# Scores of a normed attention layer on quarters of TensorE's rows in four banks, a third slot at a layer border, and values in memory of their own

**Profile.** The page is one execution under the profiler, slowest core; times in us unless marked ns, Lnnn a source line. Parts: engine busy times, 40 slices in busy tenths (PEclk is TensorE's granted clock), DMA queues, the critical chain, the costliest instruction groups (busy, mean ns, idle before and its releaser), DMA issues.

```text
span 406.9 us, 7412 instructions
## 1 busy us (share of the span) xinstructions
PE 396.3 (97%) x2894; PEld 308.4 (76%) x2894; DVE 337.1 (83%) x460; ACT 252.8 (62%) x430; POOL 232.1 (57%) x228
## 2 busy tenths in 40 slices
PE   8999999999999998998999999999999999999997
PEld 5778866767666666694887767687599779999997
DVE  5868898989787898997799999898589888889830
ACT  4866855545664687968685966455757556355732
POOL 0475987799985365255434665460895455424640
PEclk9999999999999999999999999999999999999999
DMA  8521110000000000022300100003110000000000
GB/s 270 150 66 41 54 53 1 0 2 0 2 1 2 0 2 0 2 78 56 103 26 2 40 16 0 2 0 104 46 35 0 2 0 2 27 0 14 15 28 26
DMA packets 8683, 12.87 MB, mean 32 GB/s; under 512 B 943, under 2 KB 3452, under 8 KB 8649
## 3 DMA queue, kind: packets, MB, share of 16 engines
q1 hardware_dynamic: 8472, 12.02, 10.0%
q10 hardware_dynamic: 176, 0.39, 0.3%
HBM read 11.35 MB, written 1.05 MB: 30 GB/s over the span
## 4 chain that ended last, share of the span: by engine, by line
PE 89%; DVE 5%; ACT 4%; issue 1%; DVEq 0%
PE ps L651 20%; PE ps L714 17%; PE ps L665 16%; PE ps L510 9%; PE ps L734 9%; PE ps L619 5%; PE ps L538 3%; PE ps L590 2%; PE ps L683 2%; DVE mx L1006 2%; DVE prob L1017 2%; PE ps L556 1%; ACT pT L834 1%; PE ps L446 1%; PE ps L566 1%
## 5 line engine op out<-in xcount | busy, mean ns | idle before, releaser
L1017 DVE TENSOR_TENSOR prob<-ps,mx 128x539 f32<-128x539 f32 (+2 forms) x128 | 96.3, 795 | 6.4
L1006 DVE TENSOR_REDUCE mx<-ps 128x16 f32<-128x1232 f32 x64 | 92.1, 1439 | 10.2 <-PE ps L619 8.6
L834 ACT COPY pT<-ps 128x512 f32<-128x512 f32 x128 | 68.8, 591 | 46.5 <-PE ps L665 45.0
L1164 POOL TENSOR_TENSOR prob<-prob,rec 128x1024 f32<-128x1024 f32 x48 | 91.9, 1914 | 0.0
L714 PE MATMUL ps<-pT,vw 128*128 128x512 f32 (+1 forms) x160 | 74.9, 596 | 0.8 <-ACT pT L840 0.8
L850 ACT ACTIVATE prob<-prob 128x1232 f32<-128x1232 f32 x48 | 59.2, 1241 | 22.4 <-DVE prob L1017 22.4
L665 PE MATMUL ps<-vectors_sb,prob 128*128 128x128 f32 (+1 forms) x544 | 71.1, 274 | 0.7 <-ACT pT L834 0.6
L665 PEld LDWEIGHTS ps<-vectors_sb,prob 128*128 128x128 f32 (+1 forms) x544 | 60.3, 140 | 9.9 <-issue 6.8
L1162 POOL TENSOR_TENSOR rest<-prob,rec 128x208 f32<-128x208 f32 x48 | 26.6, 554 | 71.8 <-DVE rec L1035 68.3
L1146 POOL TENSOR_TENSOR pairs<-prob 128x608 f32<-128x608 f32 x32 | 41.0, 1281 | 40.4 <-ACT prob L850 23.1
L651 PE MATMUL ps<-m_hi,xT_hi 128*128 128x512 f32 x144 | 57.3, 398 | 1.0 <-DVE prob L1017 1.0
(11 more groups left out here) (128 smaller groups left out, 672.6 us busy)
## 6 DMA issues: line engine op xcount, KB each, us to landing
w_sb<-in_w SPq DMA_DIRECT2D x36, 256.0 KB, 2.7
xT<-in_x SPq DMA_DIRECT2D x4, 256.0 KB, 5.5
out_x<-out_sb SPq DMA_DIRECT2D x7, 128.0 KB, 1.8
ctx_sb<-in_ctx ACTq DMA_DIRECT2D x1, 308.0 KB
w_sb<-in_w SPq DMA_DIRECT2D x2, 128.0 KB, 2.2
vectors_sb<-in_vectors SPq DMA_DIRECT2D x1, 205.5 KB, 5.1
out_x<-out_sb SPq DMA_DIRECT2D x2, 64.0 KB, 1.6
pT<-in_ranks ACTq DMA_DIRECT2D x1, 70.1 KB
```

What stands on the lines that cost most here:

```text
L834: last = nc.scalar.copy(to[:, 4 * i:4 * i + 4], ps[:, bank + i].rearrange("p (c n) -> p c n", n=P))
L1006: nc.vector.tensor_reduce(to, by_heads, AX.X, ALU.max).then_inc(s_max, 1)
L1017: nc.vector.tensor_tensor(by_head(prob[:, t % RING])[:, heads], scores_, mx[:, t % RING, heads].unsqueeze(2).to_broadcast([P, number, KEYS ...
L1164: nc.gpsimd.tensor_tensor(middle, middle, by_two.to_broadcast([P, PAIRS, 2, HALF]), ALU.mult).then_inc(s_prob, 1)
```

**Starting point.**

| what | value |
|---|---|
| median of three runs | 408.65 us |
| the profiled execution | 408.69 us |
| its span in the profile | 406.9 us |
| TensorE (PE) busy | 396.3 us, 97% |
| VectorE (DVE) busy | 337.1 us, 83% |
| ScalarE (ACT) busy | 252.8 us, 62% |
| GpSimd (POOL) busy | 232.1 us, 57% |
| granted TensorE clock | 1.00 |
| TensorE's share of the chain that ended last | 89% |

**Task.**

```python
# layers 0, 2, 3
logits = jnp.einsum('bhqd,bhkd->bhqk', x @ Wq, ctx @ Wk) * scale + col_bias
x = jnp.einsum('bhqk,bhkd->bhqd', softmax(logits), ctx @ Wv) @ Wo + bo + x
# layer 1
q = (rmsnorm(x, norm_w) @ wq)            # (B, T, 16, 8)
k, v = cond @ wk, cond @ wv              # 4 groups of 8
scores = jnp.einsum('btgrd,bsgd->bgrts', qg, k) * scale
x = x + jnp.einsum('bgrts,bsgd->btgrd', softmax(scores), v) @ wo
```

**Change tried.** From tile 8 of layer 1 on, each of the three passes of a tile's scores is four matmuls, one for each 32 rows of TensorE, of 308 columns, into banks 0, 1, 2 and 3. The gathering bank moves from 7 to 3, the slots to banks 4 to 7 (with banks 0 and 1 as a third slot before the first scores and again from layer 1's last scores to layer 2's first). Layer 1's group outputs, before in the gathering bank and in three steps, take a slot and are one step. Layer 0's values go to places of the products' memory that layer 0 leaves free. Layer 0's first scores wait for the high parts only, and for the low parts at their third pass; x is loaded and awaited in two parts; two pieces of the first weights are split by GpSimd instead of VectorE; the bias is built later. The lists of steps are written anew for all engines.

```diff
-SETUP_BANK, OUT_BANK = 2, 7
+SETUP_BANK, OUT_BANK = 2, 3
+QUARTERS_FROM = TILES // 2
-SPLIT_BY_VECTOR = [(0, "wk", i) for i in range(4)]
+SPLIT_BY_VECTOR = [(0, "wk", i) for i in range(2)]
...
-free_banks = [0, 3, 5]
+free_banks = [6, 0, 4]
 for step in TENSOR:
     if step[0] == "scores" and 0 in free_banks:
         free_banks.remove(0)
+        THIRD_SLOT[step] = LAST_USE[0]
+    if step == ("scores", NORMED, TILES - 1):
+        free_banks.append(0)
+        LAST_USE[0] = (*step, 0)
...
+        value_places = [m_[:, BATCH] for m_ in (m_first, m_second)]
+        def values_of(l, c, number):
+            if l == 0:
+                return value_places[c // (PAIRS // 2)][:, c % (PAIRS // 2) * BK:(c % (PAIRS // 2) + number) * BK]
+            return spare[:, c * BK:(c + number) * BK]
...
                 if n == WRING - 1:
-                    for b in range(BATCH):
-                        sp.dma_start(xT[:, b], x[b]).then_inc(s_x, 16)
+                    sp.dma_start(xT[:, 0], x[0]).then_inc(s_first_x, 16)
+                elif WRING <= n < WRING + BATCH - 1:
+                    sp.dma_start(xT[:, n - WRING + 1], x[n - WRING + 1]).then_inc(s_x, 16)
...
+                if t >= QUARTERS_FROM:
+                    if t == QUARTERS_FROM:
+                        pe.wait_ge(s_resid, nth("residual", l - 1, BATCH - 1))
+                    for step in range(3):
+                        for group in range(GROUPS):
+                            mm = product(step, slice(P // GROUPS * group, P // GROUPS * (group + 1)), group, 0, group % 2 * GK, GK)
+                            if step == 2:
+                                mm.then_inc(s_scores if group == GROUPS - 1 else s_quarters, 1)
+                    return
...
+                if ("scores", l, t) in THIRD_SLOT:
+                    released(THIRD_SLOT["scores", l, t])
...
+                if l == 0 and t == 0:
+
+                    pe.wait_ge(s_act, BY_ACT["m", l, PAIRS - 1, 0])
+                    for step, (x_, m_) in enumerate(((hi, flat_hi), (lo, flat_hi), (hi, flat_lo))):
+                        if step == 2:
+                            pe.wait_ge(s_dve, BY_DVE["m", l, PAIRS - 1, 0])
...
-            def group_outputs(l, n):
+            def group_outputs(l, b):
+
+                bank = take("o", l, b)
+                pe.wait_ge(s_act, max(BY_ACT["turn", l, 2 * (TPB * b + TPB) - 1, 0], BY_ACT["vw", l, b, 0]))
+                for c in range(3):
+                    for group in range(GROUPS):
...
+                    if l == NORMED + 1 and b == 0:
+
+                        pe.wait_ge(s_shift, 2 * (NORMED + 1) * TILES)
...
+                if l == NORMED and t >= QUARTERS_FROM:
+                    dve.wait_ge(s_quarters, (GROUPS - 1) * (t - QUARTERS_FROM + 1))
+                    by_heads = ps[:, 0:GROUPS, 0:GK].rearrange("p g (h k) -> p g h k", k=KEYS)
+                    halves = [by_heads[:, 0:2], by_heads[:, 2:4]]
```

More of the change, by code:

```diff
@@ L116 @@
 TENSOR_ORDER = """
[L117 to L118 removed]
+ctx0.0 marks0.0 k0.0 k0.1 k0.2 k0.3 m0.0 m0.1 m0.2 m0.3 m0.4 m0.5 m0.6 m0.7 scores0.0 v0.0 v0.1 scores0.1 v0.2 v0.3
+scores0.2 others0.0 vw0.0 scores0.3 turn0.0 vw0.1 vw0.2 scores0.4 turn0.1 turn0.2 vw0.3 turned0.0 scores0.5 turn0.3
 v1.0 turn0.4 k1.0 turn0.5 scores0.6 turn0.6 turn0.7 out0.0 scores0.7 out0.1 out0.2 turn0.8 turn0.9 scores0.8 out0.3
[L120 removed]
@@ L121 @@
[L121 to L130, removed]
@@ L141 @@
[L141 to L144, removed]
+out0.4 out0.5 scores0.9 turn0.10 turn0.11 out0.6 turn0.12 turn0.13 scores0.10 turn0.14 turn0.15 out0.7 turn0.16
@@ new lines @@
+scores0.11 out0.8 turn0.17 out0.9 sums1.0 out0.10 scores0.12 out0.11 out0.12 out0.13 scores0.13 turn0.18 turn0.19
+out0.14 newx0.0 turn0.20 scores0.14 turn0.21 turn0.22 turn0.23 out0.15 scores0.15 turn0.24 sums1.1 out0.16 out0.17
+out0.18 scores1.0 turn0.25 out0.19 out0.20 turn0.26 scores1.1 turn0.27 out0.21 out0.22 turn0.28 turn0.29 scores1.2
+out0.23 newx0.1 turn0.30 scores1.3 turn0.31 turn1.0 out0.24 out0.25 out0.26 scores1.4 turn1.1 turn1.2 out0.27 vw1.0
+scores1.5 turn1.3 turn1.4 vw1.1 out0.28 out0.29 scores1.6 turn1.5 newx0.2 sums1.2 out0.30 out0.31 scores1.7 turn1.6
@@ new lines @@
+turn1.7 turn1.8 recs1.0 scores1.8 turn1.9 turn1.10 o1.0 scores1.9 turn1.11 turn1.12 newx0.3 proj1.0 scores1.10
+turn1.13 turn1.14 turn1.15 turn1.16 turn1.17 scores1.11 turn1.18 vw1.2 recs1.1 sums1.3 scores1.12 o1.1 vw1.3
+scores1.13 turn1.19 turn1.20 turn1.21 proj1.1 turn1.22 scores1.14 turn1.23 turn1.24 k2.0 k2.1 scores1.15 k2.2 k2.3
+recs1.2 m2.0 m2.1 m2.2 m2.3 m2.4 m2.5 m2.6 m2.7 o1.2 turn1.25 turn1.26 scores2.0 turn1.27 turn1.28 v2.0 turn1.29
+scores2.1 turn1.30 v2.1 recs1.3 scores2.2 v2.2 v2.3 proj1.2 scores2.3 turn1.31 turn2.0 others2.0 scores2.4 turn2.1
@@ new lines @@
+o1.3 turn2.2 scores2.5 turn2.3 turn2.4 vw2.0 proj1.3 scores2.6 turn2.5 turn2.6 vw2.1 vw2.2 scores2.7 turn2.7 vw2.3
+turned2.0 out2.0 scores2.8 out2.1 turn2.8 turn2.9 out2.2 out2.3 scores2.9 turn2.10 out2.4 turn2.11 out2.5 out2.6
+scores2.10 turn2.12 turn2.13 out2.7 turn2.14 scores2.11 turn2.15 turn2.16 out2.8 out2.9 turn2.17 turn2.18 scores2.12
+out2.10 out2.11 out2.12 scores2.13 out2.13 turn2.19 out2.14 turn2.20 out2.15 turn2.21 scores2.14 turn2.22 k3.0 k3.1
+scores2.15 turn2.23 k3.2 k3.3 out2.16 turn2.24 m3.0 out2.17 out2.18 m3.1 m3.2 out2.19 out2.20 m3.3 m3.4 out2.21
@@ new lines @@
+out2.22 m3.5 m3.6 out2.23 m3.7 v3.0 scores3.0 turn2.25 turn2.26 v3.1 v3.2 scores3.1 turn2.27 turn2.28 v3.3 rows3.0
+scores3.2 turn2.29 turn2.30 others3.0 turn2.31 scores3.3 out2.24 out2.25 out2.26 turn3.0 scores3.4 turn3.1 turn3.2
+out2.27 out2.28 scores3.5 out2.29 turn3.3 out2.30 out2.31 turn3.4 turned3.0 scores3.6 turn3.5 turn3.6 vw3.0 vw3.1
+scores3.7 turn3.7 turn3.8 out3.0 out3.1 scores3.8 turn3.9 out3.2 out3.3 turn3.10 scores3.9 turn3.11 vw3.2 vw3.3 out3.4
+out3.5 out3.6 out3.7 scores3.10 out3.8 turn3.12 turn3.13 out3.9 rows3.1 scores3.11 turn3.14 turn3.15 out3.10 out3.11
@@ L145 @@
+scores3.12 turn3.16 turn3.17 out3.12 out3.13 turn3.18 scores3.13 turn3.19 out3.14 out3.15 turn3.20 turn3.21 scores3.14
+turn3.22 out3.16 rows3.2 out3.17 out3.18 out3.19 scores3.15 rows3.3 out3.20 turn3.23 turn3.24 turn3.25 out3.21
+turn3.26 out3.22 out3.23 turn3.27 turn3.28 out3.24 out3.25 out3.26 out3.27 turn3.29 turn3.30 turn3.31 out3.28 out3.29
+out3.30 out3.31
 """
 SCALAR_ORDER = """
-split0.wk0 ctx0.0 split0.wk1 split0.wk2 split0.wk3 split0.wq0 k0.0 x0.0 k0.1 x0.1 k0.2 x0.2 m0.0 split0.wq1 k0.3 m0.1
@@ L168 @@
-exp3.11 exp3.12 vw3.2 exp3.13 vw3.3 turn3.20 turn3.21 turn3.22 exp3.14 turn3.23 turn3.24 rows3.2 exp3.15 turn3.25
-turn3.26 turn3.27 turn3.28 turn3.29 turn3.30 turn3.31 rows3.3
+split0.wk0 ctx0.0 split0.wk1 split0.wk2 split0.wk3 k0.0 k0.1 x0.0 split0.wq0 k0.2 split0.wq1 split0.wv0 k0.3 m0.0 m0.1
+m0.2 m0.3 m0.4 split0.wv1 m0.5 m0.6 m0.7 split0.wv2 split0.wv3 x0.1 x0.2 x0.3 v0.0 v0.1 split1.wk0 exp0.0 v0.2 v0.3
+exp0.1 split1.wv0 others0.0 exp0.2 vw0.0 turn0.0 split2.wk0 vw0.1 vw0.2 exp0.3 turn0.1 turn0.2 vw0.3 turned0.0 exp0.4
@@ new lines @@
+turn0.3 v1.0 turn0.4 k1.0 exp0.5 turn0.5 turn0.6 turn0.7 split2.wk1 split2.wk2 exp0.6 exp0.7 turn0.8 turn0.9 exp0.8
+turn0.10 turn0.11 turn0.12 exp0.9 turn0.13 turn0.14 turn0.15 turn0.16 split2.wk3 exp0.10 exp0.11 turn0.17 split2.wq0
+sums1.0 exp0.12 turn0.18 turn0.19 newx0.0 turn0.20 turn0.21 exp0.13 turn0.22 turn0.23 exp0.14 turn0.24 exp0.15
+turn0.25 sums1.1 turn0.26 turn0.27 turn0.28 turn0.29 exp1.0 exp1.1 newx0.1 turn0.30 turn0.31 exp1.2 turn1.0 turn1.1
+turn1.2 exp1.3 vw1.0 turn1.3 turn1.4 vw1.1 exp1.4 wide1.0 turn1.5 exp1.5 newx0.2 sums1.2 exp1.6 turn1.6 turn1.7
@@ new lines @@
+turn1.8 recs1.0 turn1.9 turn1.10 exp1.7 exp1.8 turn1.11 turn1.12 newx0.3 exp1.9 turn1.13 turn1.14 turn1.15 turn1.16
+turn1.17 wide1.1 turn1.18 vw1.2 recs1.1 sums1.3 exp1.10 exp1.11 newx1.0 vw1.3 turn1.19 turn1.20 turn1.21 exp1.12
+turn1.22 turn1.23 turn1.24 k2.0 k2.1 newx1.1 exp1.13 k2.2 wide1.2 k2.3 split2.wq1 recs1.2 m2.0 m2.1 m2.2 split2.wv0
+m2.3 m2.4 m2.5 exp1.14 m2.6 m2.7 exp1.15 turn1.25 turn1.26 split2.wv1 turn1.27 turn1.28 split2.wv2 split2.wv3 v2.0
+exp2.0 turn1.29 turn1.30 wide1.3 recs1.3 v2.1 v2.2 exp2.1 v2.3 turn1.31 split3.wk0 exp2.2 turn2.0 others2.0 exp2.3
@@ new lines @@
+split3.wk1 split3.wk2 newx1.2 turn2.1 turn2.2 exp2.4 turn2.3 turn2.4 vw2.0 turn2.5 turn2.6 exp2.5 vw2.1 vw2.2 turn2.7
+vw2.3 newx1.3 turned2.0 split3.wk3 exp2.6 exp2.7 split3.wq0 turn2.8 turn2.9 turn2.10 exp2.8 turn2.11 turn2.12 exp2.9
+turn2.13 turn2.14 turn2.15 turn2.16 exp2.10 turn2.17 turn2.18 exp2.11 exp2.12 turn2.19 turn2.20 exp2.13 turn2.21
+turn2.22 k3.0 k3.1 turn2.23 exp2.14 k3.2 k3.3 split3.wq1 split3.wv0 m3.0 turn2.24 m3.1 m3.2 exp2.15 split3.wv1 newx2.0
+m3.3 newx2.1 m3.4 m3.5 split3.wv2 m3.6 m3.7 v3.0 newx2.2 turn2.25 turn2.26 split3.wv3 v3.1 v3.2 turn2.27 turn2.28
@@ new lines @@
+exp3.0 v3.3 rows3.0 exp3.1 turn2.29 turn2.30 turn2.31 others3.0 exp3.2 turn3.0 exp3.3 exp3.4 turn3.1 turn3.2 turn3.3
```

(153 more changed lines are left out.)

51 lines of the change are left out of this document (removed).

**After the run.** About level: a run takes 0.47% less time than it did.

The changed kernel takes 406.44 us (median of 13 runs, 404.85 to 408.17) against 408.52 us of the kernel before (13 runs, 408.16 to 409.29): the ratio is 0.9953, 95% interval 0.9941 to 0.9965. It is faster by 2.1 us, just under half of the 4.3 us forecast. Its runs spread over 3.3 us, those of before over 1.1 us.

What follows compares the result with a forecast made beforehand. TensorE, busy 396.3 of 406.9 us, was taken to bound the kernel, VectorE's 3.61 us idle to bound layer 1's gain; 3.0, 0.7 and 0.6 us gave 408.65 - 4.3 = 404.3 us, range 402.0 to 407.3 us.

Steps and rivals of the forecast that it cites:

- The start: Kernel's start: scores waiting only for the high part and first quarter of x, and fewer VectorE splits, may bring 0.6 us.
- Quarters: Layer 1's score tiles from tile 8: four matmuls at once save TensorE 8 x 0.64 = 5.1 us, 3.0 us taken.
- The border: Layer 1 to layer 2: a third slot lets keys and combined matrices run ahead, 0.7 us of 1.05 us TensorE idle.
- The way to slower: Group outputs in a rotating slot cause four 1.5 us stalls, quarters do not overlap beyond two: 413.4 us; slower 0.10.
- values in memory of their own: Values put in memory of their own were claimed to cost nothing.

**Why the prediction was half right.**

The direction and the range (402.0 to 407.3 us) held; the gain was 2.1 us instead of 4.3 us. The main cause of the missing half is at the start, in a step that was given the wrong sign.

- **The start, forecast as 0.6 us gained, cost about 2.4 us instead.** The forecast was that earlier scores and fewer splits on VectorE would shorten it. The change builds the bias late, between the last key-query product and the first shift, and lets GpSimd make two of the first weights' splits. VectorE's three small operations for the bias have both inputs in SBUF; beside GpSimd's subtractions they took 1.18, 1.44 and 1.32 us, where they take 0.36, 0.35 and 0.36 us alone. In the profiled execution the first shift came late, TensorE stood still for 2.03 us, and its clock was at half from 31.5 to 35 us, 1.7 us more; the clock did not fall in every execution. With the bias early and the two splits back on VectorE, and all else changed, the kernel took 403.68 us, against 406.11 us of the changed kernel on the same chip: 2.4 us. With nothing changed but GpSimd waiting for the bias it took 404.24 us. With the bias alone moved early, and GpSimd's two splits still running beside its last operation and beside VectorE's second split, it took 407.45 us. The prediction counted the splits taken off VectorE as a gain, had no term for the later bias, and never asked what runs beside them. Of the 0.6 us little came: with the start put back in that way, the second tile's scores start at 27.52 us, before at 27.48 us, and tile 8 of layer 1 at 142.15 us, before at 142.58 us.
- That such operations wait for GpSimd is stated by the Trainium skill, "SBUF — State Buffer", section "Who interferes with whom": a VectorE instruction with two SBUF inputs contends with a GpSimd instruction that reads SBUF. The traces agree: 0.35 us alone, 1.2 to 1.4 us beside GpSimd, while VectorE's subtractions for the keys' low parts, with one input in PSUM, took 0.80 us each in the changed kernel, both the one at 11.36 us, beside GpSimd, and the one at 13.08 us, with GpSimd idle.
- **Quarters: the mechanism was right, the size too small.** Four matmuls at once on quarters of TensorE's rows, instead of two on halves, were forecast to take 0.64 us a tile against 1.28 us; measured from the tile's first matmul to the next step it is 0.63 us against 1.21 us. Of the 5.1 us that eight tiles save in this way the prediction let 3.0 us pass, because VectorE idled only 3.61 us and was taken to bound the loop. With the quarters taken out and the same lists, the stretch from tile 8 to layer 2 took 50.26 us instead of 46.42 us: 3.84 us pass. TensorE's idle time in it hardly grew (3.02 us without, 3.12 us with quarters), so VectorE was not the bound it was taken for. The 5.1 us were a little too much as well: a group's busy time runs to the end of its last matmul, which overlaps the next step, and by the distances between starts eight tiles save 8 x (1.21 - 0.63) = 4.6 us. Of the 0.8 us between that and 3.84 us, about half is missing between tiles 10 and 11, where a new wait of 0.30 us for the exponential stands; the rest was not traced.
- **The border, forecast as 0.7 us, gave about 0.9 us.** The whole stretch from tile 8 to layer 2's first scores shrank by 4.76 us (51.18 to 46.42 us); less the 3.84 us of the quarters, 0.9 us are left for the third slot and the new lists together. They weren't told apart, and as the 3.84 us were measured under lists written for quarters, the division is an estimate. Taking the slot away under the new lists costs 6.5 us, but that is no measure of its gain, since the lists count on it.
- **The way to slower did not happen**: group outputs in a rotating slot caused no stall that shows. TensorE's idle time in the stretch is 2.92 us before and 3.08 us after. That the values in memory of their own cost nothing was not measured by itself.

The sum closes: the kernel with the start put back is 5.0 us faster than before (403.68 against 408.68 us), which is 3.84 + 0.9 us and 0.3 us of rest. The profiles place the rest ahead of tile 8 of layer 1 (0.4 us) and behind layer 2's first scores (213.1 us to the end before, 212.6 us after); neither was traced. The start takes 2.4 us away again. That leaves 2.6 us, which is what the changed kernel showed on the same chip (406.11 against 408.68 us); over its 13 earlier runs it was 2.1 us.

**What to carry to other kernels.**

Before a small VectorE operation is moved, look at what GpSimd does at the new place: with two SBUF inputs it can be four times as long there, and it matters when the first step of a pipeline waits for it. When a start is rewritten, price it like a stage of its own, by what each engine waits for last; idle time of an engine in a window does not say that work may be put into it. And to price a group of overlapping matmuls, take the distance from its first start to the start of the next step, not its busy time.
